# Attention loop issued one key tile deep, with each group's normalisation deferred into the next group

### Which function is being tuned?

```python
q = (x @ Wq.T + bq)            # (2, 4096, 2048) -> 16 heads of 128
k = x @ Wk.T + bk              # (2, 4096, 128), one head
v = x @ Wv.T + bv
mask = pos[None, :] < pos[:, None]
scores = where(mask, einsum('bhtd,bsd->bhts', q, k) * scale, -1e30)
attn = softmax(scores) * row_valid
out = einsum('bhts,bsd->bhtd', attn, v) @ Wo.T + bo
x = layernorm(x + out)
hidden = fwht(silu(x @ W1.T) * (x @ W3.T))     # H = 8192
x = layernorm(x + hidden @ W2.T)
```

### What was edited?

In the loop over key tiles the two matmuls that use an exponential (`emit_avrs`) are held back by one tile: the program emits them after the next tile's scores, and the last pair of a group after the loop. The reciprocal chain on VectorE (r1 to r5) stays at the group's end. The spreading matmuls, the ScalarE copy and the final multiplication go into a closure `fin` that is emitted in the next group, at its third key tile, and for the last group after the loop. Buffers, banks and the arithmetic are as before.

```diff
--- before.py
+++ after.py
@@ -362,11 +362,32 @@
         attnT_wr = []
         sig_ctr = 0
         first_attnT = True
+        st3 = {"rb_rd": rb_rd, "rb2_rd": rb2_rd, "fin": None}
+
         for k in range(J):
             for g in range(NG):
                 avbank = 2 + (g % 2)
                 avp = pb[avbank]
                 rs_mm = None
+                pend = None
+                niter = (k + 1) * 4
+                it = 0
+
+                def emit_avrs(slot, sig, first, last_av, texp,
+                              avp=avp, avbank=avbank):
+                    em.op("t", lambda e, avp=avp, slot=slot, sig=sig,
+                          first=first, last_av=last_av: MM(
+                        e, avp[:], vP[:, sig * 128:sig * 128 + 128], pbuf[slot],
+                        first, last_av),
+                        waits=_mx(texp, tVP, av_rd[avbank] if first else None),
+                        inc=False)
+                    rs = em.op("t", lambda e, slot=slot, first=first,
+                               last_av=last_av: MM(
+                        e, pb[4][0:1, :], ONEC, pbuf[slot], first, last_av),
+                        waits=_mx(rs_rd, tCB) if first else ())
+                    pbuf_rd[slot] = rs
+                    return rs
+
                 for c in range(k + 1):
                     for q4 in range(4):
                         sig = 4 * c + q4
@@ -389,50 +410,59 @@
                             pbuf[slot], qp[:], AF.Exp, scale=SC),
                             waits=_mx(dep, pbuf_rd[slot]))
                         qk_rd[bank] = texp
-                        first = (c == 0 and q4 == 0)
-                        last_av = (c == k and q4 == 3)
-                        em.op("t", lambda e, avp=avp, slot=slot, sig=sig,
-                              first=first, last_av=last_av: MM(
-                            e, avp[:], vP[:, sig * 128:sig * 128 + 128], pbuf[slot],
-                            first, last_av),
-                            waits=_mx(texp, tVP, av_rd[avbank] if first else None),
-                            inc=False)
-                        rs_mm = em.op("t", lambda e, slot=slot, first=first,
-                                      last_av=last_av: MM(
-                            e, pb[4][0:1, :], ONEC, pbuf[slot], first, last_av),
-                            waits=_mx(rs_rd, tCB) if first else ())
-                        pbuf_rd[slot] = rs_mm
+                        if it == 2 and st3["fin"] is not None:
+                            st3["fin"]()
+                            st3["fin"] = None
+                        if pend is not None:
+                            rs_mm = emit_avrs(*pend)
+                        pend = (slot, sig, it == 0, it == niter - 1, texp)
+                        it += 1
+                rs_mm = emit_avrs(*pend)
                 r1 = em.op("v", lambda e: e.tensor_scalar_add(RR[0:1, 0:512], pb[4][0:1, :], 1e-30),
                            waits=_mx(rs_mm, rr_war[0]))
                 rr_war[0] = None
                 rs_rd = r1
                 r2 = em.op("v", lambda e: e.reciprocal(RR[0:1, 512:1024], RR[0:1, 0:512]), waits=_mx(r1))
                 r3 = em.op("v", lambda e: e.tensor_copy(RB2[0:1, 0:512], RR[0:1, 512:1024]),
-                           waits=_mx(r2, rb2_rd[0]))
+                           waits=_mx(r2, st3["rb2_rd"][0]))
                 r4 = em.op("v", lambda e: e.tensor_sub(RR[0:1, 0:512], RR[0:1, 512:1024], RB2[0:1, 0:512]),
                            waits=_mx(r3))
                 r5 = em.op("v", lambda e: e.tensor_copy(RB2[0:1, 512:1024], RR[0:1, 0:512]),
-                           waits=_mx(r4, rb2_rd[1]))
-                em.op("t", lambda e: MM(e, pb[5][:], ONER, RB2[0:1, 0:512], True, False),
-                      waits=_mx(r3, rb_rd), inc=False)
-                b2 = em.op("t", lambda e: MM(e, pb[5][:], ONER, RB2[0:1, 512:1024], False, True),
-                           waits=_mx(r5))
-                rb2_rd = [b2, b2]
+                           waits=_mx(r4, st3["rb2_rd"][1]))
                 rsl = (k * NG + g) % 2
-                rc = em.op("s", lambda e, rsl=rsl: e.copy(recB[rsl], pb[5][:]),
-                           waits=_mx(b2, recB_rd[rsl]))
-                rb_rd = rc
                 dst = attnT.rearrange("p (h x) -> p h x", x=1024)[
                     :, 4 * g:4 * g + 4, k * 128:k * 128 + 128]
-                tv = em.op("v", lambda e, avp=avp, rsl=rsl, dst=dst: e.tensor_mul(
-                    dst, avp[:], recB[rsl]),
-                    waits=_mx(rs_mm, rc, q_last_mm if first_attnT else None))
+
+                def make_fin(avp=avp, avbank=avbank, rsl=rsl, dst=dst,
+                             rs_mm=rs_mm, r3=r3, r5=r5, fat=first_attnT,
+                             qlm=q_last_mm):
+                    def fin():
+                        em.op("t", lambda e: MM(
+                            e, pb[5][:], ONER, RB2[0:1, 0:512], True, False),
+                            waits=_mx(r3, st3["rb_rd"]), inc=False)
+                        b2 = em.op("t", lambda e: MM(
+                            e, pb[5][:], ONER, RB2[0:1, 512:1024], False, True),
+                            waits=_mx(r5))
+                        st3["rb2_rd"] = [b2, b2]
+                        rc = em.op("s", lambda e, rsl=rsl: e.copy(
+                            recB[rsl], pb[5][:]),
+                            waits=_mx(b2, recB_rd[rsl]))
+                        st3["rb_rd"] = rc
+                        tv = em.op("v", lambda e, avp=avp, rsl=rsl, dst=dst: e.tensor_mul(
+                            dst, avp[:], recB[rsl]),
+                            waits=_mx(rs_mm, rc, qlm if fat else None))
+                        av_rd[avbank] = tv
+                        recB_rd[rsl] = tv
+                        attnT_wr.append(tv)
+                    return fin
+
+                st3["fin"] = make_fin()
                 first_attnT = False
-                av_rd[avbank] = tv
-                recB_rd[rsl] = tv
-                attnT_wr.append(tv)
                 p0_step()
                 p0_step()
+        st3["fin"]()
+        st3["fin"] = None
+        rb_rd = st3["rb_rd"]
         tAT = _mx(*attnT_wr)
 
         wo_rd = [_mx(tAT), _mx(tAT)]
```

### Where does the old version spend its time?

How to read it: one execution, slowest core, us unless ns; L and a number is a source line. 1 busy time by engine, 2 the same in 40 slices (tenths; PEclk the granted TensorE clock), 3 DMA queues, 4 the chain that set the end, 5 groups by cost and what they waited for, 6 DMA issues and landing times.

```text
span 4905.8 us, 29419 instructions; the slowest of 8 cores (4827.0 to 4905.8 us)
## 1 busy us (share of the span) xinstructions
PE 3190.6 (65%) x10080; PEld 1016.8 (21%) x10080; DVE 726.9 (15%) x1064; ACT 770.9 (16%) x1387; POOL 150.0 (3%) x280
## 2 busy tenths in 40 slices
PE   4683455555555555655688388888888887673763
PEld 1230000000010111110122133333333333221221
DVE  1113322111111111011122500000000000003003
ACT  1221112222222222222111510111111110000000
POOL 1000000000000000000000000000000000000000
PEclk8895555555555555555577587878988889996997
DMA  6423100000000000000132211111111112332333
GB/s 183 127 86 100 29 22 26 17 17 14 12 17 10 16 9 17 9 9 13 36 100 78 91 56 47 48 52 52 56 52 56 52 52 73 108 106 95 105 111 97
DMA packets 96470, 276.78 MB, mean 56 GB/s; under 512 B 11716, under 2 KB 11844, under 8 KB 91976
## 3 DMA queue, kind: packets, MB, share of 16 engines
q0 software_dynamic: 34512, 139.48, 9.7%
q1 hardware_dynamic: 61816, 135.43, 8.8%
HBM read 224.54 MB, written 50.33 MB: 56 GB/s over the span
## 4 chain that ended last, share of the span: by engine, by line
PE 57%; DMA 14%; ACT 12%; DVE 11%; issue 6%; ACTq 0%; DVEq 0%; SPq 0%; POOL 0%; POOLq 0%
PE pb L177 57%; ACT GA L388 7%; DMA GA<-W2P 7%; DMA W2P<-GA 5%; DVE RR L409 2%; DVE pb L385 2%; DVE GA L599 2%; ACT GA L228 2%; DVE GA L232 1%; DMA GA<-X1S 1%; ACT GA L610 1%; ACT GA L596 1%; DMA GA<-XBT 1%; DVE LNS L689 0%; DVE RR L412 0%
## 5 line engine op out<-in xcount | busy, mean ns | idle before, releaser
L177 PE MATMUL pb<-GA 128*128 128x512 bf16 x8576 | 2569.1, 440 | 875.9 <-ACT GA L388 587.9
L177 PEld LDWEIGHTS pb<-GA 128*128 128x128 bf16 x8576 | 880.4, 105 | 2494.3 <-issue 1914.1
L177 PE MATMUL pb<-GA,CB 128*1 128x512 bf16 (+2 forms) x1216 | 632.2, 539 | 502.3 <-DVE GA L232 217.9
L388 ACT ACTIVATE GA<-pb 128x512 bf16<-128x512 f32 x576 | 343.9, 597 | 1349.5 <-PE pb L177 982.1
L177 PEld LDWEIGHTS pb<-GA,CB 128*1 128x1 bf16 (+2 forms) x1216 | 111.2, 97 | 990.4 <-issue 989.2
L385 DVE TENSOR_TENSOR pb<-pb,GA 128x512 f32<-128x512 f32 x128 | 89.5, 699 | 1351.4 <-PE pb L177 1351.4
L599 DVE TENSOR_TENSOR GA<-GA,pb 128x512 bf16<-128x512 f32 x128 | 88.0, 687 | 1224.5 <-PE pb L177 1100.8
L232 DVE CAST GA<-pb 64x512 bf16<-64x512 f32 x256 | 164.0, 678 | 501.3 <-DMA W2P<-GA 339.2
L228 ACT CAST GA<-pb 64x512 bf16<-64x512 f32 x256 | 136.3, 578 | 249.2 <-PE pb L177 166.5
L610 ACT ACTIVATE GA<-pb 128x512 bf16<-128x512 f32 x128 | 76.4, 597 | 619.1 <-PE pb L177 619.1
L596 ACT ACTIVATE GA<-pb 128x512 f32<-128x512 f32 x128 | 76.1, 594 | 522.3 <-PE pb L177 522.3
(11 more groups left out here) (59 smaller groups left out, 457.5 us busy)
## 6 DMA issues: line engine op xcount, KB each, us to landing
GA<-W2P SPq DMA_DIRECT2D x256, 256.0 KB, 2.6
GA<-W2T POOLq DMA_DIRECT2D x128, 256.0 KB, 3.8
W2P<-GA SPq DMA_DIRECT2D x128, 256.0 KB, 4.0
GA<-W1S POOLq DMA_DIRECT2D x64, 512.0 KB, 3.8
GA<-W3S POOLq DMA_DIRECT2D x64, 512.0 KB, 3.8
GA<-XBT POOLq DMA_DIRECT2D x8, 2048.0 KB, 13.0
GA<-WQS POOLq DMA_DIRECT2D x4, 2048.0 KB, 9.5
GA<-XOWN SPq DMA_DIRECT2D x1, 8192.0 KB, 32.2
```

The costliest lines, as they stand in the source:

```text
L177: return e.matmul(out, lhsT, rhs, start=start, stop=stop, skip_group_check=True)
L388: texp = em.op("s", lambda e, qp=qp, slot=slot: e.activation(pbuf[slot], qp[:], AF.Exp, scale=SC), waits=_mx(dep, pbuf_rd[slot]))
```

### What were the times without the change?

| what | value |
|---|---|
| time, median of 2 runs | 4857.62 us |
| the profiled execution's own time | 4907.66 us |
| its span (slowest core, core 4) | 4905.8 us |
| PE busy | 3190.6 us, 65% |
| DVE, ACT busy | 726.9 us (15%), 770.9 us (16%) |
| PE idle before plain 128x512 matmuls, put down to the exponential (L388) | 587.9 us |
| exponential (L388), x576 | mean 597 ns |
| mask add (L385), x128 | mean 699 ns |
| reciprocal (L409), x32 | mean 3341 ns |
| store of a transformed piece (W2P<-GA), issue to landing | 4.0 us, median |

### Did it help?

The kernel now needs 20.9% less time.

The changed kernel takes 0.7914 of the time of the kernel before, 95% interval [0.7893, 0.7935]: about 3850 us against 4865.38 us (the median of all its 11 runs is 3862.21 us). In some runs the cores of one die, or of both, are granted a lower clock and the run is some per cent longer; the ratios leave such runs out where a kernel has others.

What follows compares the result with a forecast made beforehand. The prediction took TensorE, in series with the softmax at half clock, to bound attention. Savings of 412, 210 and 190 us less 40 summed to 770, giving 4088 us; another 180 for clock gave 3910, range 3740 to 4110.

Steps and rivals of the forecast that it cites:

- overlap within groups: Attention's key tiles at half clock: 448 plain tiles save 412 us, 128 masked ones 210, less 40 for exposed exponentials.
- clock within groups: Attention's long groups: busier TensorE gets a clock of some 0.7 on average, taking off another 180 us.
- shorter gaps between groups: At each attention group's end: about 10 us in place of 16, 32 times, saving 190 us.
- the tile at full clock: Attention's key-tile loop: at full clock the exponential's chain limits a plain tile to about 0.8 us.
- The clock gaps at each group's end: At each attention group's end: clock gaps keep the clock gain from exceeding 180 us; no size of their own.
- what holds the group's end: Group's end: two weight-transform steps with a 4 us store between hold TensorE, the reciprocal chain no longer; about 10 us.
- The charge of 40 us for the exposed last exponential: At each attention group's end: the exposed last exponential gives back 1.2 us per group, 40 us.
- The way to slower: Stages after attention: 1700 us at clock 0.5, not 0.85 to 0.89, cost about 1060 us, ending at 5150; slower: 0.015.

### Why was the prediction right, and where its terms were off?

The forecast was 3910 us with 3740 to 4110 as range; the kernel takes about 3850 us. The mechanism was right: overlap first, a higher clock second, shorter group ends third. The forecast's gain was 950 us, and attention on core 4 got 1011 us shorter; the table below has the parts.

**The main cause.** Before, TensorE stood in series with the exponential. Issuing the next tile's scores first puts the exponential under matmuls, and the busier TensorE is granted more clock. With only this part of the change the kernel took 4018.22 us against 4871.76 us before (ratio 0.8234 [0.8186, 0.8282]), and attention on core 4 fell from 2038.6 to 1195.1 us: 843 of the 1011 us that the whole change takes out of it. The other part alone, each group's normalisation moved into the next group, took 4665.15 us and 192 us out of attention, with the clock still at 0.50.

**Overlap and clock.** The prediction had 1.55 us for a plain tile (one without the mask) at half clock; the trace has 1.48 there, which is three matmuls back to back. It let all 448 plain and 128 masked tiles get shorter. Inside groups only 544 distances from one tile to the next can: 420 that lead to a plain tile, 420 × (2.47 − 1.48) = 416 us, and 124 that lead to a masked one, for which no clean half-clock stretch is in the trace; at the forecast's own 1.64 us each they are 203 us. So of the 840 us that the held-back matmuls alone won within groups, some 620 are overlap and some 220 clock, an estimate. The forecast had 582 (412 + 210 − 40) and 180.

That the clock rises when TensorE's idle time is filled was shown on the kernel before: with two useless matmuls in each tile's idle time the granted clock went from 0.50 to 0.84 in a stretch of long groups, a plain tile at full clock took 1.84 us instead of 2.47, and the kernel 0.9372 [0.9262, 0.9482] of its time.

| part of attention's gain, core 4 | forecast, us | measured, us |
|---|---|---|
| overlap within groups | 582 | some 620 (estimate) |
| clock within groups | 180 | some 220 (estimate) |
| shorter gaps between groups | 190 | 224 |
| deferral's cost within groups | none | −53 |

**A term that was mis-sized: the tile at full clock.** The forecast had about 0.8 us; it is 0.92. The chain that binds two tiles is scores to exponential 0.49, exponential to its matmul 0.73, the two matmuls 0.31 each, 1.84 us together. The forecast did not say what its 0.8 was made of. A higher clock than guessed made up for it, which was luck: 0.82 in a stretch of long groups (1150 to 1250 us) instead of 0.7.

**The clock gaps at each group's end: right.** In one gap of the changed kernel the clock falls from 1.00 (709 to 711 us) to 0.50 (713 to 721 us), and the next group's first five or six tiles run at half clock, 1.48 us each where nothing else stands between them. With 14 useless matmuls in each gap the gaps stayed as long and the clock still fell inside them, but it was back when the first tiles came, and attention took 946.0 instead of 1027.3 us (kernel 3765.85 us).

**The step that failed: what holds the group's end.** The prediction said that the reciprocal chain no longer holds up TensorE there, and that the two weight-transform steps with the 4 us store between them do. The length was about right (9.45 us from the last row sum to the next scores, forecast 10; its sum took 16 for the time before, where its own reading of the rows has 16.9). The store does end last, but only 1.06 us after the chain. With two staging buffers, so that no cast waits for that store, the gap fell by 1.35 us on average and no more. The reciprocal chain of 6 us still stands on VectorE in front of the second step's casts, and TensorE waited 3.33 us for these even then. The Trainium skill, page "TensorE: Matmul & The Clock Gate", section "Architectural detail: the array is 16× 32×32, not 1× 128×128", says that the queues of ScalarE and VectorE are strictly first in, first out; the trace agrees, as the cast starts only as the chain's last instruction ends (698.59 + 0.41, then 698.93). The chain was taken off TensorE's path as an operand and stayed on it as a queue entry.

**The charge of 40 us for the exposed last exponential: right in kind.** A group's last tile has no next scores to run under. With the held-back matmuls alone the 31 gaps, counted from a group's last exponential to the next group's first, took 588.6 us, before 591.7: this stretch did not get shorter while every tile did. Counted as above, the 28 plain and 4 masked distances that the forecast had too many are 28 × 0.99 + 4 × 1.64 = 34 us.

**A cost that the prediction put at nothing: the deferred work inside the next group.** The spreading matmuls and the copy now stand between a group's first tiles, and within groups this costs 53 us (659.1 against 606.5 with the held-back matmuls alone). At half clock the distance from a group's third to its fourth exponential is 2.55 us with them and 1.48 without.

**The way to slower** (the later stages lose their clock) did not come: on core 2 they took 2435 us before and 2439 after, and 800 us of the feed-forward ran there at 0.88 both before and after.

### What carries over to other kernels?

When a loop's matmul needs what another engine makes of the matmul just before, issue the next round's independent matmul first, and price the step twice: once by the longest engine at the present clock, once by the chain at full clock, since here a busier TensorE was granted more (0.50 before, 0.82 after). After moving work off an engine's path, look at the queue of the engine that still does it: whatever stands behind it in that queue is still held. What a gap costs is its length plus the slow tiles behind it.

### What did the runs show that was not expected?

- Useless matmuls paid. In the kernel before two per tile took 6% off the time, in the changed kernel 14 per gap took another 81 us out of attention.
- Even at half clock the two useless matmuls per tile cost nothing: with 0.50 granted, the first tiles of the filled kernel's groups still took 2.47 to 2.48 us, though the idle time was 0.84 us and two matmuls at 0.515 us each would need 1.03. From start to start these two took 0.40 and 0.43 us.
- How soon a matmul of 512 columns starts after the one before depends on the pair. In the changed kernel, from V product to row sum (weights of one column) and from row sum to scores it is 0.31 us each at full clock and 0.515 at half; when V product directly follows scores and waits for nothing, it is 0.23 and 0.40, although the weights differ. The useless matmuls, with the same weights as the one before, start 0.22 and 0.43 apart. Why the pairs with the row sum take longer isn't shown.
- A VectorE reciprocal on one partition and 512 values takes 3.34 us, while the subtraction of the same size takes 0.68.
